# Expert outputs gathered by halves of a group inside slots 54 to 77 of a decoder layer with a mixture of experts

## What was changed

Three things are changed.

- The order of the slots. Each table is now made from the counts of every group (CNTS, one more small copy on VectorE for each group), and lists the slots by the group in which their first token lies, and within a group by expert. The table's instructions work on 6 x 16 or 8 x 16 numbers instead of 16, in fewer dependent steps (TAB1_STEPS from 19 to 16, TAB2_STEPS from 26 to 21, of which the first table's last part, `first_used`, has 4 instead of 3). After NEED[g] slots all outputs of group g are there: 48, 48, 48, 48, 55, 63, 71 slots, and REAL for the last group.
- The loads, weighing and adding. y_rows is loaded in 16 halves of a group (two tiles, 512 KB) into eight buffers YB, which lie in on-chip memory that the slots don't use. SyncE issues the first eight behind the loads of slots 58 to 65, four more at slots 67, 69, 75 and 76, and the last four behind its last slot load. In slots 54 to 77 ScalarE weighs one output of one half (two instructions of 128x256), and GpSimd adds it to X with one instruction of 128x512. So 12 halves (24 of the 32 tiles) are done in the slots. After the slots GpSimd adds the half 12 and tile 31, and VectorE weighs and adds tiles 26 to 30.
- The stores are of half a group each (256 KB), 16 of them, the first seven between the slots' loads.

To make this possible, ScalarE's and GpSimd's lists are written out from slot 52 on, and SyncE's from slot 56. TensorE's and VectorE's slot code is not touched. The diff, cut to its core:

```diff
-TAB1_STEPS, TAB2_STEPS = 19, 26
+TAB1_STEPS, TAB2_STEPS = 16, 21
...
-YCH = 8
-YT = TILES // YCH
+YBUF = 8
+HALVES = TILES // 2
+NEED = [max(EARLY + NEXP, TOPK * GT * (g + 1) + NEXP - 1) for g in range(GROUPS)]
+COMB = list(range(54, 78))
+POOL_HALVES, POOL_TILES = [12], [31]
+DVE_TILES = [26, 27, 28, 29, 30]
+assert NEED[GROUPS - 1] == NSLOT
...
+POOL_ADDS = [(2 * (a // 2), 2) for a in range(0, len(COMB), 2)] + [(2 * h, 2) for h in POOL_HALVES] + \
+    [(i, 1) for i in POOL_TILES]
+assert sorted([i for at, n in POOL_ADDS for i in range(at, at + n)] + DVE_TILES) == list(range(TILES))
...
-        Y01 = w_words[:, 0:TOPK * TILES * D].rearrange("p (i k d) -> p i k d", k=TOPK, i=TILES)
+        def y_half(v):
+            return v.rearrange("p (i k d) -> p i k d", i=2, k=TOPK)
+        YB = [y_half(ar(a, 4 * D)) for a in (1536, 2560, 3584, 7168, 8192, 9216)] + \
+            [y_half(old(a, 4 * D)) for a in (560, 1584)]
...
-            with sp.Fori(EARLY // IN, NSLOT // IN) as t:
+            with sp.Fori(EARLY // IN, 14) as t:
...
+            y_t = y_rows.rearrange("(i p k) d -> p i k d", k=TOPK, p=P)
+            def y_load(h):
+                g = h * 2 // GT
+                if h >= YBUF:
+                    sp.wait_ge(s["f_p"], 2 * (h - YBUF) + 2)
+                if h * 2 % GT == 0 and g < GROUPS - 1:
+                    for k in range(IN):
+                        sp.wait_ge(YSC[k], (NEED[g] + (IN - 1 - k)) // IN * 16)
+                if h * 2 % GT == 0 and g == GROUPS - 1:
+                    full = sp.value_load(REAL[0:1, 0:1], min_val=TOPK * NTOK // P, max_val=NSLOT)
+                    for k in range(IN):
+                        sp.wait_ge(YSC[k], (full + (IN - 1 - k)) // IN * 16)
+                sp.dma_start(YB[h % YBUF], y_t[:, 2 * h:2 * h + 2]).then_inc(YIN[h % YBUF], 16)
+            def store(h):
+                tiles_h = (2 * h, 2 * h + 1)
+                added = [a for a in range(2 * len(POOL_ADDS)) if POOL_ADDS[a // 2][0] in tiles_h]
+                if added:
+                    sp.wait_ge(s["f_p"], added[-1] + 1)
+                sums = [a for a, i in enumerate(DVE_TILES) if i in tiles_h]
+                if sums:
+                    sp.wait_ge(s["f_r"], sums[-1] + 1)
+                sp.dma_start(out_t[:, 2 * h:2 * h + 2, :], X[:, 2 * h:2 * h + 2, :]).then_inc(s["out_done"], 16)
+            for n in range(14 * IN, NSLOT):
                 if n % 2 == 0:
                     rows = row_pair(sp, n // 2)
                 load(n, n % IN, rows[n % 2])
-            full = sp.value_load(REAL[0:1, 0:1], min_val=TOPK * NTOK // P, max_val=NSLOT)
-            for k in range(IN):
-                sp.wait_ge(YSC[k], (full + (IN - 1 - k)) // IN * 16)
-            y_t = y_rows.rearrange("(i p k) d -> p i k d", k=TOPK, p=P)
-            for c in range(YCH):
-                sp.dma_start(Y01[:, YT * c:YT * (c + 1)], y_t[:, YT * c:YT * (c + 1)]).then_inc(YIN[c], 16)
-            for c in range(YCH):
-                sp.wait_ge(s["f_r"], YT // 2 * (c + 1))
-                sp.wait_ge(s["f_p"], YT // 2 * (c + 1))
-                sp.dma_start(out_t[:, YT * c:YT * (c + 1), :], X[:, YT * c:YT * (c + 1), :])\
-                    .then_inc(s["out_done"], 16)
+                if 58 <= n < 66:
+                    y_load(n - 58)
+                if n >= 66 and n % 2 == 0:
+                    store((n - 66) // 2)
+                if n in (67, 69):
+                    y_load(YBUF + (n - 67) // 2)
+                if n in (75, 76):
+                    y_load(YBUF + 2 + n - 75)
+            store(7)
+            store(8)
+            y_load(12)
+            y_load(13)
+            store(9)
+            y_load(14)
+            y_load(15)
+            for h in range(10, HALVES):
+                store(h)
             for k in range(IN):
                 sp.wait_ge(YSC[k], 16 * ((NSLOT + IN - 1 - k) // IN))
-            sp.wait_ge(s["out_done"], 16 * YCH)
+            sp.wait_ge(s["out_done"], 16 * HALVES)
...
+            def add_y(a):
+                at, n = POOL_ADDS[a // 2]
+                pool.wait_ge(s["f_w"], a + 1)
+                if a % 2:
+                    pool.wait_ge(s["f_p"], a)
+                y = YB[at // 2 % YBUF][:, at % 2:at % 2 + n, a % 2, :]
+                pool.tensor_tensor(X[:, at:at + n, :], X[:, at:at + n, :], y, ALU.add).then_inc(s["f_p"], 1)
+            with pool.Fori(EARLY // IN, 13) as t:
                 for k in range(IN):
                     y_scatter(t * IN + k, k)
-            for n in range(NSLOT // IN * IN, NSLOT):
+            for n in range(13 * IN, NSLOT):
                 y_scatter(n, n % IN)
-            for i in range(1, TILES, 2):
-                pool.wait_ge(s["f_w"], i // 2 + 1)
-                pool.wait_ge(s["f_s"], i + 1)
-                pool.tensor_tensor(X[:, i, :], X[:, i, :], Y01[:, i, 0, :], ALU.add).then_inc(s["f_p"], 1)
+                if n + 2 in COMB:
+                    add_y(COMB.index(n + 2))
+            for a in range(len(COMB), 2 * len(POOL_ADDS)):
+                add_y(a)
...
+            def weigh(a):
+                at, n = POOL_ADDS[a // 2]
+                b = at // 2 % YBUF
+                act.wait_ge(YIN[b], 16 * (at // 2 // YBUF + 1))
+                for i in range(n):
+                    y = YB[b][:, (at + i) % 2, a % 2, :]
+                    ins = act.activation(y, y, ACT.Copy, scale=RW[:, 1 - a % 2, at + i:at + i + 1])
+                ins.then_inc(s["f_w"], 1)
+            with act.Fori(EARLY // IN, 13) as t:
                 for k in range(IN):
                     c_tanh(t * IN + k, k % 2)
                     c_gh(t * IN + (k - 1), (k - 1) % 2)
@@ -972,20 +1044,21 @@
                     if k % 2 == 0:
                         rows = row_pair(act, t * 2 + k // 2 + 1)
                     meta((k + 2) % IN, rows[k % 2])
-            for n in range(NSLOT // IN * IN, NSLOT):
+            for n in range(13 * IN, NSLOT):
                 c_tanh(n, n % 2)
                 c_gh(n - 1, (n - 1) % 2)
                 c_y(n - 2, (n - 2) % IN, (n - 2) // IN)
                 if n + 2 < NSLOT:
-                    meta((n + 2) % IN, row_pair(act, (n + 2) // 2)[0])
+                    if n % 2 == 0:
+                        rows = row_pair(act, (n + 2) // 2)
+                    meta((n + 2) % IN, rows[n % 2])
+                if n in COMB:
+                    weigh(COMB.index(n))
             c_gh(NSLOT - 1, (NSLOT - 1) % 2)
             for n in range(NSLOT - 2, NSLOT):
                 c_y(n, n % IN, n // IN)
-            for c in range(YCH):
-                act.wait_ge(YIN[c], 16)
-                for i in range(YT * c + 1, YT * (c + 1), 2):
-                    act.activation(Y01[:, i, 0, :], Y01[:, i, 0, :], ACT.Copy, scale=RW[:, 1, i:i + 1])\
-                        .then_inc(s["f_w"], 1)
+            for a in range(len(COMB), 2 * len(POOL_ADDS)):
+                weigh(a)
...
+                dve.tensor_copy(CNTS[:, ds(g, 1), :].rearrange("p a e -> p (a e)"), RUN[:, GT, :])
...
             def counts(first):
-                link(dve.tensor_tensor(cnt, RUN[:, 0, :], ECAP[:, :], ALU.subtract))
-                link(dve.tensor_scalar(CWI, cnt, 0.0 if first else float(P - 1), None, ALU.add))
-                link(dve.tensor_scalar(CWI, CWI, 7, None, ALU.arith_shift_right))
-                link(dve.tensor_copy(nt, CWI))
+                n, w, flat = parts(first)
+                link(dve.tensor_tensor(TF[:, 0:n], CNTS[:, 0:n], ECAP[:, :].unsqueeze(1).broadcast_to([P, n, NEXP]),
+                                       ALU.subtract))
+                if first:
+                    dve.tensor_copy(pidx, TOK[:, 0:1])
+                    dve.tensor_scalar(TI[:, n], TF[:, n - 1], 0.0, None, ALU.add)
+                link(dve.tensor_scalar(TI[:, 0:n], TF[:, 0:n], float(P - 1), None, ALU.add))
+                z = n + 1 if first else n
+                link(dve.tensor_scalar(flat(TI[:, 0:z]), flat(TI[:, 0:z]), 7, None, ALU.arith_shift_right))
+                link(dve.tensor_copy(flat(TF[:, 0:z]), flat(TI[:, 0:z])))
+                if first:
+                    dve.memset(TM[:, 0], 0.0)
+                    link(dve.tensor_tensor(TM[:, 1:n + 1], TF[:, 0:n], TF[:, n].unsqueeze(1).broadcast_to([P, n, NEXP]),
+                                           ALU.min))
+                else:
+                    dve.tensor_copy(TM[:, 0], used)
+                    link(dve.tensor_tensor(TM[:, 1:n + 1], TF[:, 0:n], used.unsqueeze(1).broadcast_to([P, n, NEXP]),
+                                           ALU.max))
+                link(dve.tensor_tensor(TD[:, 0:w], flat(TM[:, 1:n + 1]), flat(TM[:, 0:n]), ALU.subtract))
+                link(dve.tensor_tensor_scan(TE[:, 0:w], SMALL[:, 10:11].broadcast_to([P, w]), TD[:, 0:w],
+                                            0.0 if first else float(EARLY), ALU.mult, ALU.add))
+            def places_1(first):
+                n, w, flat = parts(first)
```

(50 more changed lines are left out.)

56 lines of the change are left out of this document (29 added, 27 removed).

## What the kernel has to compute

```python
top_vals, top_idx = jax.lax.top_k(logits, TOPK)          # TOPK = 2 of NEXP = 16 experts
rw = softmax(top_vals)
gu = xt @ Wgu[e] + bgu[e]; gate, up = gu[..., ::2], gu[..., 1::2]
gated = (clip(up) + 1) * glu(min(gate))
out_e = gated @ Wd[e] + bd[e]
x = x + rw[0] * out_e[first expert] + rw[1] * out_e[second expert]
```

## Baseline

| what | value |
|---|---|
| median of 3 runs | 662.04 us (658.87 to 667.83) |
| the profiled execution | 661.61 us, its span 659.4 us |
| mean granted TensorE clock | 0.936 of full speed |
| busy: TensorE, VectorE, ScalarE, GpSimd | 530.4, 474.6, 330.6, 359.1 us |
| chain that ended last | TensorE 51%, VectorE 23%, ScalarE 8%, issue 8%, GpSimd 4%, DMA 3% |

### One profiled run, no edit

The page is one execution under the profiler, slowest core; times in us unless marked ns, Lnnn a source line. Parts: engine busy times, 40 slices in busy tenths (PEclk is TensorE's granted clock), DMA queues, the critical chain, the costliest instruction groups (busy, mean ns, idle before and its releaser), DMA issues.

```text
span 659.4 us, 12978 instructions
## 1 busy us (share of the span) xinstructions
PE 530.4 (80%) x3216; PEld 293.6 (45%) x3217; DVE 474.6 (72%) x1339; ACT 330.6 (50%) x708; POOL 359.1 (54%) x455
## 2 busy tenths in 40 slices
PE   1895978858879897888797889998789999999600
PEld 0584634522425252625252436564355565666300
DVE  4677735885577778687878767878877777777790
ACT  3862673265677676767676342533233344444420
POOL 4758260252946768677768532546633343333496
PEclk9997997969999799899999969999999999999955
DMA  8913000009500101010101123444966433444947
GB/s 307 315 68 25 0 6 0 1 9 311 165 0 7 66 1 65 6 65 1 64 1 66 41 57 57 83 110 132 202 154 104 96 80 82 94 95 99 338 172 255
DMA packets 93417, 62.62 MB, mean 95 GB/s; under 512 B 68339, under 2 KB 78711, under 8 KB 93241
## 3 DMA queue, kind: packets, MB, share of 16 engines
q1 hardware_dynamic: 73976, 44.04, 24.5%
q0 software_dynamic: 6864, 16.86, 7.8%
q10 hardware_dynamic: 12528, 1.14, 2.0%
HBM read 27.97 MB, written 25.56 MB: 81 GB/s over the span
## 4 chain that ended last, share of the span: by engine, by line
PE 51%; DVE 23%; ACT 8%; issue 8%; POOL 4%; DMA 3%; ACTq 1%; DVEq 0%; SPq 0%; POOLq 0%
PE bank L1196 5%; PE bank L1010 4%; PE bank L1212 4%; PE bank L1334 3%; PE bank L1335 3%; PE bank L1337 3%; ACT AR L818 3%; DVE AR L1620 3%; PE bank L999 3%; PE bank L1344 2%; PE bank L1226 2%; PE bank L1353 2%; PE bank L1037 2%; PE bank L1354 2%; PE bank L1057 2%
## 5 line engine op out<-in xcount | busy, mean ns | idle before, releaser
L680 POOL DMA_INDIRECT y_rows<-AR,CST x79 | 93.1, 1178 | 127.6 <-ACT AR L918 69.1
L907 ACT ACTIVATE AR<-AR 128x256 f32<-128x256 f32 x79 | 32.9, 417 | 120.0 <-DVE AR L1860 120.0
L637 POOL DMA_INDIRECT xs_rows<-AR,SLOT x64 | 63.2, 988 | 33.8 <-issue 18.8
L558 POOL TENSOR_TENSOR W<-STG,W 128x512 f16<-128x512 f32 (+1 forms) x48 | 55.3, 1157 | 47.4 <-ACT W L721 45.7
L1620 DVE RECIPROCAL AR<-bank 128x512 f32<-128x512 f32 x16 | 53.7, 3354 | 17.9 <-PE bank L1196 17.8
L818 ACT ACTIVATE AR<-bank 104x1024 f32<-104x1024 f32 (+1 forms) x48 | 48.4, 1021 | 32.6 <-PE bank L1180 32.6
L1876 DVE TENSOR_TENSOR AR<-bank,AR 128x256 f16<-128x256 f32 x79 | 33.6, 425 | 41.6 <-ACT AR L911 41.6
L1608 DVE TENSOR_REDUCE MX<-bank 128x8 f32<-128x616 f32 x64 | 48.4, 794 | 16.3 <-PE bank L1145 16.1
L1344 PE MATMUL bank<-ID,AR 128*128 128x128 f32 x158 | 32.2, 285 | 13.7 <-DVE AR L1871 13.7
L1196 PE MATMUL bank<-AR,VCUR 104*32 104x512 f32 (+1 forms) x256 | 36.7, 676 | 6.9 <-ACT AR L818 5.7
L719 ACT ACTIVATE STG<-W 128x512 f32<-128x512 f32 (+1 forms) x48 | 29.9, 622 | 22.2 <-POOL W L558 20.7
(11 more groups left out here) (253 smaller groups left out, 1390.4 us busy)
## 6 DMA issues: line engine op xcount, KB each, us to landing
W<-in_wexp SPq DMA_DIRECT2D x16, 768.0 KB, 5.7
W<-y_rows SPq DMA_DIRECT2D x8, 1024.0 KB, 14.1
X<-in_x SPq DMA_DIRECT2D x4, 1024.0 KB, 11.9
out<-X SPq DMA_DIRECT2D x8, 512.0 KB, 3.9
CST<-in_cst SPq DMA_DIRECT2D x1, 1309.0 KB, 8.5
CST<-xs_rows ACTq DMA_DIRECT2D x79, 1.0 KB, 1.7
y_rows<-AR,CST POOLq DMA_INDIRECT x79
xs_rows<-STG SPq DMA_DIRECT2D x9, 129.0 KB
```

What stands on the lines that cost most here:

```text
L558: pool.tensor_tensor(w[:, 1], STG[:, q], w[:, 0], ALU.subtract).then_inc(s["w_split"], 1)
L637: pool.indirect_dma_start(xs_rows, bass.IndirectOffsetOnAxis(ap=SLOT[:, par, k, j:j + 1], axis=0), RB[:, par, j, :], None, bounds_check=XS ...
L680: pool.indirect_dma_start(y_rows, bass.IndirectOffsetOnAxis(ap=NIX[:, k:k + 1], axis=0), CY[:, k, :], None, bounds_check=TOPK * NTOK - 1, ...
```

## A guess before measuring

It took a tight TensorE, VectorE, ScalarE ring of 2.58 us a slot, then a 35.25 us tail, as the bound. Span 659.4 - 23.1 - 1.0 + 6 + 1 + 1.3 = 643.6, forecast 646 us, range 637 to 657.

## On the chip

The kernel now needs 0.91% less time.

| | before | after |
|---|---|---|
| median of 20 runs each | 661.95 us (657.26 to 670.66) | 655.51 us (652.77 to 660.17) |
| ratio, 95% interval | | 0.9909 (0.989 to 0.9929) |
| profiled execution | 661.61 us, span 659.4 | 660.17 us, span 658.4 |
| second profiled execution | | 655.60 us, span 653.8 |

The change makes the kernel 0.9% faster. I forecast 2.4%. The time lies inside the range, but the gain is well under half of what the sum said.

What follows compares the result with a forecast made beforehand.

Steps and rivals of the forecast that it cites:

- what the slots pay: Slots from 54 on: cost of the moved work, 6 us for weighing and adding plus 1 us for DMA.
- The tail: From ScalarE's last slot copy (T0) to the end: 35.25 us falls to 12.1, a gain of 23.1 us.
- the tables: Slot tables before the slots: fewer but wider steps and copies of the counts, +1.3 us, bounds 0 and 3.
- (b): Slots with an add: GpSimd's add stretches VectorE's L1867, the phase slides to 0.27 us, period 2.71 us.
- (a): ScalarE in the twelve slots with `row_pair`: two weighings make tanh some 0.4 us late, slot 2.95 us.
- What bounds the kernel: Slots: a tight ring of TensorE, VectorE and ScalarE, 2.58 us a slot; then 35.25 us from T0 to the end.
- (c): DMA in the slots: y_rows loads ahead of scatters delay their landing, 1 us in all, 0 to 8.
- the deep queue: Eight loads queued at once from 609.62 delay late scatters in the kernel before; their going gives back 1.0 us.
- rival 4: Slot 54's weighing waits for the first y load, up to 3 us once or more: 649 to 655; chance 0.07.
- Rival 1: The adds find the gaps, rings stay at 2.58 us and the slots pay nothing: 639; chance 0.12.
- Rival 2: The add holds VectorE without sliding phase, 0.8 to 1.16 us a slot: 659 to 668, or 655; chance 0.14.
- Rival 3: Every scatter lands late (6.63 us), the index waits 1.6 us in each of 24 slots: 677; chance 0.05.

Runs made afterwards that it cites:

- add_after_index: Changed kernel, GpSimd's add in a slot also waiting until VectorE has made the index of the slot three further on; 651.94 us, ratio 0.9847 to the kernel before.
- both_short: Changed kernel, weighing and add in slots 54 to 77 both cut to 8 of 256 columns; 644.56 us, ratio 0.9705 to the kernel before.
- index_small_loads: Changed kernel with the add after the index and all sixteen y_rows loads fetching 8 of 128 partitions; 646.88 us, ratio 0.975 to the kernel before.
- after_again: Changed kernel as it is, run again for a second profile (the second execution); median 655.03 us, ratio 0.9867 to the kernel before.
- one_slot_later: Changed kernel with weighing and adding one slot later (55 to 78), loads where they were; 654.84 us, ratio 0.9886 to the kernel before.
- loads_two_earlier: Changed kernel with the first eight y_rows loads two slots earlier, behind slots 56 to 63; 655.63 us, ratio 0.9891 to the kernel before.
- short_weigh: Changed kernel, ScalarE's weighings in slots 54 to 77 cut to 8 of 256 columns, adds full; 653.21 us, ratio 0.9839 to the kernel before.
- late_loads_small: Changed kernel, the last four y_rows loads (halves 12 to 15) fetching 8 of 128 partitions; 654.22 us, ratio 0.987 to the kernel before.
- weigh_3_1: Changed kernel, ScalarE weighing one tile in slots with row_pair and three in the others, all one slot later; 653.23 us, ratio 0.9855 to the kernel before.
- spread: Changed kernel with y_rows loads in the odd slots and stores in the even ones; 655.66 us, ratio 0.9882 to the kernel before.
- memset_for_add: Changed kernel, GpSimd's adds in slots 54 to 77 replaced by a memset of a scratch tile for a like time; 647.87 us, ratio 0.9747 to the kernel before.
- short_add: Changed kernel, GpSimd's adds in slots 54 to 77 cut to 8 of 256 columns, weighing full; 648.07 us, ratio 0.9764 to the kernel before.

## Looking back

### Why the prediction was wrong

The step that failed is the term for what the slots pay. The prediction had 6 + 1 - 1.0 = 6 us for scatters 52 to 77; the second execution paid 13.7. The tail and the tables came out within about 1 us of their terms. Within the failed term, part (b) was priced too low, the two ends of the stretch were priced at next to nothing, and (a) and (b) were combined as they don't combine. That 655.5 us still lies between 637 and 657 is owed to the width of the range, and not to its terms.

**What bounds the kernel, and the tail: right.** T0 to the end was forecast at 12.1 us and took 12.6 and 13.1; the gain of 23.1 was 22.7 and 22.2. The adds begin at T0 + 2.2 (648.08 against 645.85) and take 2.70 + 1.59 = 4.3 us, as in the working. The small excess lies behind them: from the end of the adds to the end of the span are still 6.1 us, so the 0.6 us taken off for the smaller last store was not there. The last halves were landed in time.

**The tables: right.** +1.3 forecast. In the second execution scatter 0 is 2.1 us late, of which 1.35 is already there at the first group, and scatters 0 to 24 add 0.8: 1.6 for the change. The first chain by itself grew by 1.1 (forecast +0.9).

**(b), the add against VectorE: the right mechanism, mis-sized.** The prediction took x = 0.8 - 2x = 0.27 and a period of 2.71. Adding alone made a period of 2.92, and the 25 slots 7.3 us longer. Two inputs of that line were too small. The add is 1.28 us and not the 1.16 of L558; in add_after_index, where L1967 doesn't meet it, it is still 1.26, so that is its own length. The scatter takes up to 1.2 and not 0.97, as it now starts while L1970 is at work (last section). Together they end the add 0.3 us later: x = 1.1 - 2x = 0.37 and a period of 2.81. The remaining 0.1 us is in GpSimd: the factor 2 needs a scatter that follows ScalarE at once, and with 1.17 + 1.29 us of work and 0.45 between them GpSimd is itself full at 2.91 us, each scatter behind the add before it. That the two rings settle where they are equally long is my reading of these numbers. It fits that the weighing, which delays VectorE's ring, leaves the slot at 2.93 and shortens the stretch to 0.40; no run was made to test it alone. The slip was to let 1.4 us of idle time stand for room and never to add up GpSimd's own ring: an add of 1.16 fits into it, an add and a scatter that both grow don't. The held index, 1.6 us each time, had no term at all.

**(a), the weighing: there alone, gone beside the adds.** Twelve slots with 0.4 us late are 4.8 us; alone it cost 3.9, of which 1.9 are in slots 55 to 72, 0.11 a slot. The working took 2.95 us for the slots with `row_pair` and 2.71 for the others, mean 2.83. Alternating slots of that kind are not in the traces: with the adds the mean is 2.92 to 2.93 with the weighing or without it, and the slots of after lie between 2.77 and 3.03 without such a pattern. So in the middle slots the two costs don't add; the larger one stands.

**(c), the DMA, and the two ends: too low.** I had +1 here and -1.0 for the deep queue that goes, nothing in sum. both_short pays 2.8 us with hardly any work of ScalarE and GpSimd, and index_small_loads against add_after_index gives 4.3 us (73.7 to 69.4) for the loads' bytes. The 1.0 us were to come back in the last slots; there after_again takes 3.2 us more than before. Scatters 52 to 55 take another 3.2 us more, for which the sum had a few tenths: the held index, and the late first load that rival 4 names.

**The sum.** For scatters 52 to 77 the prediction comes to 65.4 - 1.0 + 6 + 1 = 71.4 us; 79.1 were measured. The 13.7 us over before are 3.2 from 52 to 55, 7.4 in the seventeen slots to 72 (1.6 of them the held index), and 3.2 from 72 to 77. The 7.7 us over the forecast, 1.0 of the tail and 0.3 more of the tables than forecast are 9.0 of the 10.2 us between the forecast span (643.6) and that of the second execution (653.8); the other 1.2 us stand ahead of the first group and in roundings, and are not the change's.

**The rivals.** Rival 1 (the gaps hold it) fell: even both_short, with the work cut to 8 columns, is at 644.6 and not at 639. Rival 2 named the mechanism and was too dear by its plain form: 0.8 us in each slot would be 19 us, the adds cost 7.3 alone and 8.3 beside the weighing, against a memset. The truth lay between its price and mine. Rival 3 didn't happen in all slots: single loads do delay single landings, and one on the chain of after took 6.56 us (the scatter at 623.32, on which the index at 630.09 waits). Rival 4 is shown in part: ScalarE waited 1.09 us for the first load, and the slots 52 to 55 pay 2 us that one_slot_later and loads_two_earlier don't, though most of that is the held index and not the load; in loads_two_earlier the earlier loads cost as much by a late landing.

**Open:** how much of scatters 72 to 77 (3.2 us over before) is the clock's dip and how much the stalls around it; and whether GpSimd's own ring or VectorE's sets the 2.93 us.

### What to carry to other kernels

Before work is moved onto an engine that looks idle, write down that engine's own ring with the durations it will have beside its neighbours, not those it has now: GpSimd's 0.97 + 1.16 with 0.45 between them seemed to leave room and became a ring of 2.92 us where the slot was 2.58. Two delays in one dependency ring need not add up, nor average: here one of them alone made 2.76 us a slot, the other alone 2.92, and both together 2.93, while the totals (3.9 + 7.3 against 10.9) look like a sum. So compare the steady slots and the ends apart. And try the place before the amount: the same addition behind VectorE's last instruction with two SBUF inputs, by one wait, took the stretch out of L1967, and those 25 slots were 5.5 us shorter (79.1 to 73.7), though part of that is the clock.

### What the runs showed of the hardware

- **A small index instruction held for 1.95 us.** L1984 works on 128x1 numbers and takes 0.21 us. Once or twice in a trace it took 1.5 to 1.95 (569.37 and 630.09 in after; also in after_again, short_weigh, late_loads_small, weigh_3_1, one_slot_later and spread). Each time it started 0.38 to 0.78 us after a scatter of 0.99 us with an add right behind (0.02 us), and stood until that add was over. The order alone isn't enough: in short_weigh it stayed at 0.21 once with the same times. It was never held in memset_for_add, short_add, both_short, loads_two_earlier, or any run with the add behind the index. That the add's hold begins under the scatter's record is inferred and wasn't tried by itself.
- **The scatter waits for VectorE too.** Its record is 0.97 to 1.00 us, and longer where it starts while L1966, L1970 or the index is at work: it then ends some 0.88 us after that instruction. In after, L1970 ends at 591.20 and the scatter at 592.07. In add_after_index each scatter has an add right ahead of it, yet it is 1.20 where L1967 began 0.08 us before it (594.56) and 1.00 where L1967 began 0.19 after it (591.86). Over slots 33 to 76 of all 17 traces the 522 scatters that start clear of such an instruction take under 1.02 us, and of the 226 others 206 fit the 0.88 to 0.04 us; in the other 20 VectorE had started 0.05 us before or less, and the scatter kept its 0.97 to 1.00.
- **The grant differs from one execution to the next** for the same program, 0.74 against 1.00 between 320 and 340 us, and 4.6 us of 655 go with it ahead of scatter 0, nearly as much as the whole change brings (6.4).
